# Transformer block in fp32 on eight cores: order and queue of the first loads, order of the first projections, and the engine that normalises two tiles

### Which function is being tuned?

```python
x = x + _layernorm(_L0_attn_ref(_layernorm(x), Wq, bq, Wkv, bkv, Wo, bo))
x = x + _layernorm(_L0_ffn_ref(_layernorm(x), gate_w, wd, bd, wu, bu, ws_d, bs_d, ws_u, bs_u))

# attention, for each window of 128 queries
q, k = apply_rope(q, pos), apply_rope(k, pos)
scores = jnp.einsum('bhqd,bhkd->bhqk', q_c, k_c) * scale
attn = softmax(where(allowed, scores, -inf))
y = attn @ v_c;  out = y @ Wo + bo

# feed-forward
combine = top-2 weights of softmax(x @ gate_w.T), normalised
h = gelu(x @ wd[e] + bd[e]) * combine[:, e];  out = sum_e h @ wu[e] + combine @ bu + shared(x)
```

### What was edited?

Of SyncE's loads, the key weights come ahead of the second own tile (`x_all[:, 2]`) and the first query weights behind it; the second query weights move behind the first rope tables; the meta rows move to ScalarE's queue, which keeps only them and the identity. TensorE does `keys(0)` before the transposes of set 3, and in each projection the group with the remainder of the weights comes before the one with the remainder of x. ScalarE does `xT_high(1)` before it rounds the key weights; GpSimd makes the key weights' remainder before the inverse root of set 3. VectorE takes the variance of set 3, the remainders and the first key rope in another order. Sets 4 and 5 are normalised on VectorE (`normalise_later`, a subtract and a multiply straight from mean and inverse root), in place of a shift on VectorE and a pass on ScalarE. The two roundings of the output weights (`wo_high`) move from chunks 3 and 4 to 2 and 3.

```diff
-SHIFTED = [n for n in range(SETS) if n != META_SET]
+SHIFTED = [0, 1, 3]
@@ def turns():
-    uses = [(("xT", 0), "t0"), (("xT", 1), "t1"), (("xT", 2), "t2"), (("xT", 3), "s2"), (("k", 0), "s0"),
+    uses = [(("xT", 0), "t0"), (("xT", 1), "t1"), (("xT", 2), "t2"), (("k", 0), "s0"), (("xT", 3), "s2"),
@@ SyncE
             sp.dma_start(x_all[:, 1, :], ins["x_rows"][1]).then_inc(ld_x0, 16)
-            sp.dma_start(x_meta[:, :], ins["x_meta"]).then_inc(ld_meta, 16)
+            sp.dma_start(w_raw[:, K_PART, :, :], ins["w_kv"][:, K_PART]).then_inc(ld_w[K_PART], 16)
             sp.dma_start(x_all[:, 2, :], ins["x_rows"][2]).then_inc(ld_x1, 16)
-            sp.dma_start(w_raw[:, Q_PART + 1, :, :], ins["w_q"][:, 1]).then_inc(ld_w[Q_PART + 1], 16)
+            sp.dma_start(w_raw[:, Q_PART, :, :], ins["w_q"][:, 0]).then_inc(ld_w[Q_PART], 16)
             sp.dma_start(b_col[:, :, :], ins["b_col"]).then_inc(ld_bcol, 16)
             sp.dma_start(cs[0][:, :, K_COLS[0]], ins["cs0"][:, :, K_COLS[0]]).then_inc(ld_cs0[0], 16)
+            sp.dma_start(w_raw[:, Q_PART + 1, :, :], ins["w_q"][:, 1]).then_inc(ld_w[Q_PART + 1], 16)
@@ TensorE, projection
+                pe.wait_ge(w_lo_ready[m], 1)
+                for c in range(KC):
+                    nc.tensor.matmul(bank[:, 0:n], w_lo[:, m, c, :], xT_hi[:, c, cols], start=False, stop=False)
                 wait_emptied(pe, ("xT", newest))
                 for c in range(KC):
-                    nc.tensor.matmul(bank[:, 0:n], w_hi[:, m, c, :], xT_lo[:, c, cols], start=False, stop=False)
-                pe.wait_ge(w_lo_ready[m], 1)
-                for c in range(KC):
-                    last = nc.tensor.matmul(bank[:, 0:n], w_lo[:, m, c, :], xT_hi[:, c, cols], start=False, stop=(c == KC - 1))
+                    last = nc.tensor.matmul(bank[:, 0:n], w_hi[:, m, c, :], xT_lo[:, c, cols], start=False, stop=(c == KC - 1))
@@ TensorE
-            for n in range(4):
+            for n in range(3):
                 x_transposes(n)
             keys(0)
+            x_transposes(3)
             queries(0)
@@ ScalarE
-                if n in SET_OF[2:]:
-                    wait_full(act, ("xT", SET_OF[SET_OF.index(n) - 2]))
...
-            act.dma_start(w_raw[:, K_PART, :, :], ins["w_kv"][:, K_PART]).then_inc(ld_w[K_PART], 16)
-            act.dma_start(w_raw[:, Q_PART, :, :], ins["w_q"][:, 0]).then_inc(ld_w[Q_PART], 16)
+            act.dma_start(x_meta[:, :], ins["x_meta"]).then_inc(ld_meta, 16)
             normalise_in(0)
             normalise_in(1)
             xT_high(0)
+            xT_high(1)
             w_high(K_PART)
-            xT_high(1)
             xT_high(META_SET)
@@ ScalarE, chunks
-                if c == 3:
-                    normalise_in(4)
-                    normalise_in(5)
                 if c and c % REP == 0:
                     widen_inverses(c // REP - 1)
-                if c in (3, 4):
-                    wo_high(c - 3)
+                if c in (2, 3):
+                    wo_high(c - 2)
@@ GpSimd
             rsqrt_in(2)
+            w_low(K_PART)
             rsqrt_in(3)
-            w_low(K_PART)
@@ VectorE
+            def normalise_later(n):
+                dve.wait_ge(rs_in, n + 1)
+                wait_full(dve, ("xT", SET_OF[SET_OF.index(n) - 2]))
+                nc.vector.tensor_scalar(xn_rows(n), x_rows(n), mv_in[:, n, 0:1], rs_in_sb[:, n:n + 1], ALU.subtract, ALU.mult).then_inc(xn_ready[n], 1)
...
             normalise_meta()
+            xT_low(0)
             variance_in(3)
+            xT_low(1)
             shift_in_of(3)
-            xT_low(0)
-            xT_low(1)
             xT_low(META_SET)
+            rope_in_bank(("k", 0), K_PART, kT[:, K_COLS[0]], K_COLS[0], k_roped[0])
             xT_low(3)
-            rope_in_bank(("k", 0), K_PART, kT[:, K_COLS[0]], K_COLS[0], k_roped[0])
@@ VectorE, chunks
                 if c == 3:
-                    shift_in_of(4)
-                    shift_in_of(5)
+                    normalise_later(4)
+                    normalise_later(5)
```

### Where does the old version spend its time?

The page is one execution under the profiler, slowest core; times in us unless marked ns, Lnnn a source line. Parts: engine busy times, 40 slices in busy tenths (PEclk is TensorE's granted clock), DMA queues, the critical chain, the costliest instruction groups (busy, mean ns, idle before and its releaser), DMA issues.

```text
span 169.1 us, 3157 instructions; the slowest of 8 cores (166.8 to 169.1 us)
## 1 busy us (share of the span) xinstructions
PE 140.3 (83%) x1124; PEld 113.6 (67%) x1124; DVE 108.7 (64%) x352; ACT 91.2 (54%) x240; POOL 60.3 (36%) x70
## 2 busy tenths in 40 slices
PE   0064997986999999978987899989989999999940
PEld 0044986764669776846645678979978888887820
DVE  0465579975465798588579788889833232468583
ACT  3075354779877377789465842403677253554140
POOL 0124839823518566160022025137000430551260
PEclk9999999998799999999999999999999999999998
DMA  6699970000000000009994000014000000000014
GB/s 118 146 249 195 296 295 4 0 2 4 0 0 4 0 0 4 2 2 331 309 277 209 0 0 4 0 62 126 4 0 0 0 0 0 0 0 0 4 63 185
DMA packets 4751, 12.24 MB, mean 72 GB/s; under 512 B 1008, under 2 KB 1776, under 8 KB 4352
## 3 DMA queue, kind: packets, MB, share of 16 engines
q1 hardware_dynamic: 4160, 10.92, 21.2%
q10 hardware_dynamic: 432, 0.59, 2.0%
q0 software_dynamic: 144, 0.52, 1.1%
HBM read 10.99 MB, written 1.05 MB: 71 GB/s over the span
## 4 chain that ended last, share of the span: by engine, by line
PE 53%; ACT 13%; DVE 10%; POOL 10%; DMA 6%; issue 5%; SPq 1%; POOLq 1%; ACTq 0%; DVEq 0%
PE t_bank L566 9%; PE s_bank L542 9%; DMA x_all<-x_rows 6%; ACT probs L690 6%; POOL w_lo L882 4%; PE y_bank L457 3%; PE s_bank L418 3%; PE t_bank L542 3%; PE y_bank L566 2%; PE t_bank L427 2%; PE t_bank L369 2%; PE t_bank L375 2%; PE t_bank L372 2%; PE t_bank L431 2%; PE t_bank L467 2%
## 5 line engine op out<-in xcount | busy, mean ns | idle before, releaser
L690 ACT ACTIVATE probs<-s_bank,neg_max 128x208 f32<-128x208 f32 x64 | 27.4, 439 | 15.7 <-DVE neg_max L1076 13.2
L1076 DVE CUSTOM_DVE_ANT_0 s_bank<-s_bank,mask_sb 128x208 f32<-128x208 f32 x64 | 22.1, 404 | 2.9 <-PE s_bank L418 2.8
L968 POOL TENSOR_TENSOR wu_lo<-wu_raw,wu_hi 128x512 fp32r<-128x512 f32 x6 | 8.3, 1384 | 27.1 <-ACT wu_hi L639 27.1
L418 PE MATMUL s_bank<-kT,qT 32*64 32x208 f32 x256 | 13.0, 370 | 5.1 <-ACT probs L690 2.8
L1067 DVE COPY pT_rest<-t_bank 80x512 f32<-80x512 f32 x16 | 10.9, 680 | 5.4 <-PE t_bank L431 5.3
L690 ACT ACTIVATION_READ_ACCUMULATOR probs<-s_bank,neg_max 128x1 f32 x64 | 13.4, 210 | 0.0
L1282 DVE TENSOR_TENSOR h_sb<-g_sb,s_bank 128x512 f32<-128x512 f32 x8 | 5.4, 684 | 10.5 <-PE s_bank L559 10.5
L418 PEld LDWEIGHTS s_bank<-kT,qT 32*64 32x64 f32 x256 | 5.0, 134 | 10.7 <-ACT probs L690 4.4
L542 PE MATMUL s_bank<-x2T_hi,wd_hi 128*128 128x256 f32 (+1 forms) x36 | 11.7, 326 | 0.0
L431 PE MATMUL t_bank<-ident_sb,probs 128*80 128x128 f32 x64 | 10.1, 283 | 1.7 <-ACT v_main L639 1.7
L542 PE MATMUL s_bank<-x2T_lo,wd_hi 128*128 128x256 f32 (+1 forms) x36 | 11.5, 319 | 0.0
(11 more groups left out here) (205 smaller groups left out, 409.7 us busy)
## 6 DMA issues: line engine op xcount, KB each, us to landing
wd_raw<-wd SPq DMA_DIRECT2D x1, 2304.0 KB, 11.7
wu_raw<-wu SPq DMA_DIRECT2D x1, 2304.0 KB, 17.8
wo_raw_sb<-wo SPq DMA_DIRECT2D x1, 1024.0 KB, 10.2
out_rows<-x_all SPq DMA_DIRECT2D x4, 256.0 KB, 2.1
x_all<-x_rows SPq DMA_DIRECT2D x3, 256.0 KB, 6.5
w_raw<-w_q SPq DMA_DIRECT2D x3, 256.0 KB, 8.3
cs_sb<-cs SPq DMA_DIRECT2D x2, 272.0 KB, 9.8
x_all<-x_rows SPq DMA_DIRECT2D x1, 512.0 KB, 10.4
```

The lines of the kernel that those rows point to most:

```text
L418: last = nc.tensor.matmul(s_bank[g][h * HALF:(h + 1) * HALF, 0:WINDOW], qT[head, r, group, at:at + HALF], kT[head, WINDOW_AT[b]:WINDOW_AT[ ...
L690: nc.scalar.activation(probs[:, c % 2, g, :], s_bank[g][:, 0:WINDOW], ACT.Exp, bias=neg_max[:, c % 2, g:g + 1], scale=-1.0, accum_out=row_ ...
L968: nc.gpsimd.tensor_tensor(wu_lo[:, e % BUFS, :], wu_raw[:, e, :], wu_hi[:, e % BUFS, :].bitcast(F32), ALU.subtract).then_inc(wu_lo_ready, 1)
L1076: nc.vector.tensor_tensor_reduce(out=s_bank[g][:, 0:WINDOW], in0=s_bank[g][:, 0:WINDOW], in1=mask_sb[:, c // REP, :], scale=-SCALE, scalar ...
```

### What were the times without the change?

| | us |
|---|---|
| median of 3 runs | 170.36 (170.0 to 170.54) |
| profiled execution, its own time | 170.88 |
| span of its slowest core | 169.1 (cores 166.8 to 169.1) |
| TensorE busy | 140.3 (83%) |
| VectorE busy | 108.7 (64%) |
| ScalarE busy | 91.2 (54%) |
| GpSimd busy | 60.3 (36%) |

### What was expected?

The prediction took a chain of waits without slack in the first 48 us as the bound. Its terms, -1.0 - 2.0 + 0.5 + 0.3 = -2.2 us, took 170.4 to 168.2 us, range 166.5 to 170.2.

### Faster or slower?

The edit cost 2.0% of the run time.

| | before | after |
|---|---|---|
| median, us | 170.18 (169.96 to 170.54, 4 runs) | 173.77 (172.64 to 174.1, 4 runs) |
| ratio | | 1.020 (95% interval 1.0168 to 1.0233) |
| profiled execution, own time, us | 170.88 | 174.1 |
| span of the slowest core, us | 169.1 | 172.3 |
| spans of the eight cores, us | 166.8 to 169.1 | 165.4 to 172.3 |

What follows compares the result with a forecast made beforehand.

Steps and rivals of the forecast that it cites:

- The first tiles land about 1 us sooner: Loads at the start: without the first query weights' 256 KB load sharing the time, first tiles land about 1 us sooner.
- The way to slower that was named: Start loads: single queue lands key or first query weights over 2 us later, giving 171.5 us; chance of slower 0.10.
- TensorE's first queries end 1 us earlier, and with them the weight remainders on GpSimd: Start: TensorE's first queries end 1 us earlier, as does the GpSimd group that started at 23.91 us; -1.0 us.
- Chunks 3 to 5 gain 2.0 us and give 0.8 back: Moved normalisations and roundings free ScalarE, -2.0 us; VectorE's added passes give 0.5 us back, the early rounding 0.3 us.
- Everything behind 60 us shifts along unchanged: Rest of the kernel after 60 us: keeps its length and only moves earlier, from 170.4 to 168.2 us.

### Why was the prediction wrong?

It forecast 168.2 us from 170.4; 173.77 us was measured. The main cause of the measured outcome is TensorE's granted clock: it fell to half near 75 us on some cores, where TensorE sets the pace, which cost each of them 2.4 us, and 1.5 us more on one that fell again near 92 us. The second is the start, which lost 1.3 us in the mean where 1.0 us was to be won: 0.85 us of it by the new order of the engines' work and the other 0.45 us behind that, where the clock first rises later. Between the two stands a real gain of 2.0 us in the mean. On the slowest cores of the two kernels start, gain and falls come to +1.1, -1.7 and +3.9 us, which to rounding is the 3.2 us between their spans.

- **"The first tiles land about 1 us sooner": right, and too small.** The first own tile landed at a mean of 5.75 us over the cores, after 7.6 before, and the second at 8.8 after 10.35. The way to slower that was named, key or query weights late on the single queue, did not come: they landed at 8.0 and 10.3 us, after 8.2 and 9.7.
- **"TensorE's first queries end 1 us earlier, and with them the weight remainders on GpSimd": wrong, and of the wrong sign.** The first queries end at a mean of 20.5 us over the cores, after 19.7 before, and the remainder of the last query weights starts at 23.7 us, after 22.4. The prediction gave the new order no price. VectorE and GpSimd were given other work ahead of the second tile's statistics and inverse root, so the root starts at 12.7 us, after 12.3, though the tile is there 1.5 us sooner; and on TensorE the tile's transposes wait behind the keys, and start at 14.9 us, after 14.0. So GpSimd's remainders of the first query weights are 0.85 us late already (17.2 us after 16.4), at a point where no core of before and only two of the changed kernel had reached full clock.
- **The same step counted TensorE's matmuls at a fixed price: the second half of its miss.** Behind the transposes TensorE waits 1.29 us for ScalarE's rounding of a further weight part. The clock rises for the last time at a mean of 21.2 us, after 18.5 before (on the slowest cores 23.92 us, after 20.68), and on the slowest core the second queries' groups of four matmuls take 1.11 us in place of 0.66. With TensorE's old order put back and the changed loads kept, that wait was gone, the rise was at 18.5 us and the remainder started at 22.5 us: the 1.2 us came back, and the kernel took 1.0056 of before in place of 1.020. The 1.0 us forecast did not appear even so; by the rows of that run it is the key weights' remainder on GpSimd, done ahead of the second tile's inverse root, which was not tested by itself. The changed start alone, with the old work split in chunks 3 to 5, took 1.0187 of before.
- **"Chunks 3 to 5 gain 2.0 us and give 0.8 back": right in kind, undersized.** From the remainder of the last query weights to that of transposed tile 4 took 21.4 us before and 19.6 us after, 1.8 us less where 1.2 us was forecast. By the second tile's attention output 2.0 us are gained on the mean of the cores. VectorE's two passes took 1.78 us, more than was assumed, and TensorE waited 0.39 us for VectorE there where it had waited 1.67 us for ScalarE.
- **"Everything behind 60 us shifts along unchanged": wrong, and the largest miss.** On the slowest core the stretch from the second to the third tile's output took 16.9 us before and 19.3 us after, the next 13.3 and 14.8 us, with the same instructions, since TensorE ran at 1.2 GHz for 6.8 us from 75.1 us and for 3.4 us from 92.2 us. The five cores of the changed kernel that kept their clock took 16.9 and 13.3 us. Behind 69.2 us core 1 lost 3.9 us against the core of before that was slowest, which is more than the whole 3.2 us of the result.
- **Why the same loss at 40 us had been cheap.** Before, all eight cores ran at half clock near 40 us while ScalarE set the pace. From the remainder of the last query weights to the second tile's output the six cores with 3.4 us of it took 45.9 to 46.1 us and the two with 6.8 us took 46.7 us; with that early wait of TensorE filled, and no fall there, it was 45.9 to 46.1 us. So the early fall costs nothing for 3.4 us and 0.7 us for 6.8 us; the late one costs 2.4 us for 6.8 us.
- **Why a fall on three cores counts in full.** The time is that of the slowest of eight. The change made the 18 cores that kept their clock faster (mean span 166.8 us over four executions) and gave 14 a mean of 170.8 us; each execution had at least two of these. The slowest cores with a clock of 0.98 or more had 167.7, 167.7, 167.8 and 168.4 us, and an execution's own time is 1.8 us above its slowest span: without the falls the change would stand at 169.5 to 170.2 us, an estimate. So 168.2 us would not have been reached without the falls either.
- **Where the falls come from.** With only the normalisations and roundings moved, the start being that of before, three cores fell near 73 us and one at 88 us. With the kernel before itself, and only 1.3 us of repeated TensorE work put into its wait at 39 us, the early fall of all eight cores was gone and two cores fell at 76 and 90 us (174.3 us; three of four executions were like it, the fourth took 170.8 us). And with old start order and repeated work in TensorE's waits of chunks 10 to 15, no core fell and the time was 169.62 us, 0.9943 of before, where the same kernel without the repeated work had seven cores of eight fall and took 171.87 us. So idle time of TensorE in chunks 10 to 15 is needed for the fall, and taking the early wait away makes it more frequent. The repeated work also lengthens each core's stretch by 0.3 us; but the cores of that run lie 3 us apart in time and none fell, so a mere shift in time is not a likely rival.
- **What stays open.** Before, the same waits (0.84 and 0.43 us ahead of and in chunk 11) stood in those chunks and no core fell there in the profiled execution. In 20 further executions of before three had one core with a mean clock of 0.955 or 0.960 and took 174.2 to 175.4 us, so the event seems not to be new, but rarer; these were not profiled. Why a core that fell at 40 us seldom falls at 75 us is not shown; it is no strict exchange, as two cores of the run with the changed start alone fell at both. Core 0 and core 1 of the changed kernel have the same waits 3 us apart, and only core 1 falls; what of their timing decides it was not isolated.

The Trainium skill, TensorE: Matmul & The Clock Gate, "Part 1: The HAM clock gate", says that the low clock is the default state and activity releases it. By that rule a gap in the first matmuls puts off the rise, and the trace agrees in the mean: TensorE's last wait of over 1 us ahead of the queries ends at 14.0 us before and 17.3 us after, and the last rise comes at 18.5 and 21.2 us, though one core of the changed kernel rose at 15.72 us, ahead of the gap, and stayed up. The same page of the Trainium skill, "A second HAM failure mode: psum-queue depth-cycling", describes short idles between groups of matmuls that make the clock swing; here waits of 0.4 to 0.9 us stood ahead of the falls, and with them filled the cores that fell went from seven of eight to none.

### What carries over to other kernels?

Before a wait of TensorE is removed or moved, read the granted clock core by core: a low stretch under another engine's bound is cheap, and a change can turn it into one where TensorE sets the pace. Work brought forward at the start pays only if no gap opens behind it, since matmuls at 1.2 GHz eat what was won, and only if the engines are free to take it: here the second tile landed 1.5 us sooner and its inverse root started 0.4 us later, behind other work. With a time set by the slowest core, count how many cores meet a rare event, not its mean; repeated matmuls in known waits are a quick test of whether the clock is the cause.

### What did the runs show of the hardware?

- The falls belong to single cores, on either die: cores 1, 3 and 7 of the changed kernel, cores 2 and 6 of the filled kernel before, each beside neighbours at full clock.
- TensorE need not stand still for long: on the cores of the changed kernel that fell near 75 us the only waits of over 0.15 us in the 3 us ahead were 0.84 and 0.43 us.
- Half clock costs by what sets the pace: 3.4 us of it near 40 us, where ScalarE does, cost nothing, 6.8 us cost 0.7 us, and 6.8 us near 75 us cost 2.4 us.
- Extra work on TensorE can shorten the time: 28 further matmuls took the changed kernel with TensorE's old start order from 171.87 to 169.62 us.
- A clock that has just risen can fall back: four cores of the run with the changed start alone did so at 17.6 to 19.7 us, right behind waits of 1.30 and 0.53 us, and were back at full clock 3.4 to 6.8 us later.
